# The first 12 edge tiles of a graph convolution gather raw node rows instead of table rows

**Profile.** The page is one execution under the profiler, slowest core; times in us unless marked ns, Lnnn a source line. Parts: engine busy times, 40 slices in busy tenths (PEclk is TensorE's granted clock), DMA queues, the critical chain, the costliest instruction groups (busy, mean ns, idle before and its releaser), DMA issues.

```text
span 2084.3 us, 31761 instructions
## 1 busy us (share of the span) xinstructions
PE 1555.5 (75%) x7611; PEld 1309.1 (63%) x7611; DVE 1683.0 (81%) x2038; ACT 1465.4 (70%) x1702; POOL 1533.8 (74%) x1627
## 2 busy tenths in 40 slices
PE   7778878787877778787866677676776678776766
PEld 5666666666666666666655566565665566665655
DVE  6888888888888888888867777787777788787787
ACT  3777777777777777776756777677676777676766
POOL 3777777777777777777747777777777777777775
PEclk9887878888888887888878888889787987788887
DMA  9767666676767676666647676666666666666674
GB/s 280 187 162 175 170 168 171 170 174 164 175 169 173 164 179 164 169 170 174 171 129 171 160 173 156 165 164 166 162 165 166 161 168 163 166 161 166 159 174 108
DMA packets 173117, 350.96 MB, mean 168 GB/s; under 512 B 54177, under 2 KB 86306, under 8 KB 172962
## 3 DMA queue, kind: packets, MB, share of 16 engines
q0 software_dynamic: 77376, 211.39, 39.3%
q1 hardware_dynamic: 95298, 138.99, 28.3%
q10 hardware_dynamic: 416, 0.27, 0.0%
HBM read 332.81 MB, written 17.69 MB: 168 GB/s over the span
## 4 chain that ended last, share of the span: by engine, by line
POOL 27%; issue 21%; PE 19%; DMA 16%; DVE 11%; SPq 3%; DVEq 2%; POOLq 1%; ACT 1%
POOL gathered L609 27%; PE ps L1253 12%; DMA gathered<-source_table,src_i 10%; DMA src_i<-src_cols 5%; PE ps L1274 4%; DVE work L919 3%; DVE message L930 3%; DVE work L910 2%; DVE onehot L945 2%; PE ps L1302 1%; DVEq L1035 1%; SPq L403 1%; DVE left L899 1%; PE ps L1305 1%; SPq L409 1%
## 5 line engine op out<-in xcount | busy, mean ns | idle before, releaser
L609 POOL DMA_INDIRECT gathered<-source_table,src_i x1612 | 1527.0, 947 | 535.4 <-issue 493.5
L1253 PE MATMUL ps<-right,left 128*128 128x256 f32 x3224 | 1033.1, 477 | 426.3 <-DVE message L930 415.9
L1253 PEld LDWEIGHTS ps<-right,left 128*128 128x128 f32 x3224 | 726.5, 235 | 594.0 <-DVE message L930 281.0
L696 ACT ACTIVATE ps<-work 128x1024 f32<-128x1024 f32 x404 | 414.4, 1026 | 498.2 <-DVE work L910 495.0
L910 DVE TENSOR_TENSOR work<-ps,gathered 128x1024 f32<-128x1024 f32 x404 | 490.1, 1213 | 143.5 <-DMA gathered<-source_table,src_i 107.9
L1274 PEld LDWEIGHTS ps<-onehot,message 128*128 128x128 f32 x3224 | 490.5, 220 | 34.9 <-DVE message L930 5.8
L919 DVE SCALAR_TENSOR_TENSOR work<-work,ps 128x1024 f32<-128x1024 f32 x404 | 489.0, 1210 | 28.7 <-issue 25.4
L1274 PE MATMUL ps<-onehot,message 128*128 128x64 f32 x3224 | 468.9, 296 | 4.5 <-DVE message L930 4.5
L702 ACT ACTIVATE ps<-ps 128x1024 f32<-128x1024 f32 x404 | 406.4, 1006 | 12.8
L700 ACT ACTIVATE ps<-ps 128x1024 f32<-128x1024 f32 x404 | 395.1, 978 | 0.1
L685 ACT ACTIVATE ps<-work 128x512 f32<-128x512 f32 x404 | 242.5, 600 | 79.4 <-DVE work L919 51.8
(11 more groups left out here) (83 smaller groups left out, 249.0 us busy)
## 6 DMA issues: line engine op xcount, KB each, us to landing
dst_b<-dst_row SPq DMA_DIRECT2D x136, 384.0 KB
left<-edge_feats SPq DMA_DIRECT2D x136, 384.0 KB, 4.6
gathered<-source_table,src_i POOLq DMA_INDIRECT x1612
right<-target_table SPq DMA_DIRECT2D x136, 64.0 KB
source_table<-pair_tables SPq DMA_DIRECT2D x33, 128.0 KB
target_table<-pair_tables SPq DMA_DIRECT2D x33, 128.0 KB
source_table<-gathered SPq DMA_DIRECT2D x5, 640.0 KB, 5.2
target_table<-work SPq DMA_DIRECT2D x4, 640.0 KB, 3.8
```

Source lines behind the costliest of these rows:

```text
L609: pool.indirect_dma_start(out=gathered[:, slot, k * C:(k + 1) * C], out_offset=None, in_=source_table[layer][0:nodes, :], in_offset=bass.I ...
L696: nc.scalar.activation(half, z[:, h, 0:width], ACT.Abs).then_inc(act_step, 1)
L1253: last = nc.tensor.matmul(ps[:, Z_AT[h] + k * C:Z_AT[h] + (k + 1) * C], left[:, q, e:e + P], right[:, layer, q, :], start=True, stop=True)
```

**Timings so far.**

| | before |
|---|---|
| median of 3 runs | 2088.78 us (2087.16 to 2089.16) |
| profiled execution, its own time | 2086.48 us |
| its span | 2084.3 us |
| GpSimd (POOL) busy | 1533.8 us (74%) |
| VectorE (DVE) busy | 1683.0 us (81%) |
| TensorE (PE) busy | 1555.5 us (75%) |
| ScalarE (ACT) busy | 1465.4 us (70%) |
| granted TensorE clock, share of full | 0.83 |
| first and last start of a gather (L609) | 34.1 us and 2068.8 us |
| DMA busy, 0 to 34.1 us | 0.94, 263 GB/s |
| DMA busy, 200 to 500 us | 0.69, 171 GB/s |

**Task.**

```python
def _cgconv(x, src, dst, edge_attr, Wf, bf, Ws, bs, gamma, beta, rmean, rvar):
    z = jnp.concatenate([x[dst], x[src], edge_attr], axis=-1)
    msg = jax.nn.sigmoid(z @ Wf + bf) * jax.nn.softplus(z @ Ws + bs)
    summed = jax.ops.segment_sum(msg, dst, num_segments=n)
    cnt = jax.ops.segment_sum(jnp.ones((dst.shape[0],), x.dtype), dst, num_segments=n)
    out = summed / jnp.maximum(cnt, 1.0)[:, None]
    out = (out - rmean) * jax.lax.rsqrt(rvar + BN_EPS) * gamma + beta
    return out + x
...
h = jnp.maximum(_layernorm(x, axis=-1), 0.0)    # x: 3125 x 128
x = x + two layers of _cgconv(h)
```

**Modification.** The indices of group 0 are loaded first, from ScalarE's queue. GpSimd gathers group 0's twelve tiles as raw rows of x (512 B each) into the message buffer, right behind its constants. VectorE takes their statistics, ScalarE norms and rectifies them, TensorE transposes them between the target units, and the three first quads add the product with the source weights in PSUM, so their addition becomes a copy. Group 0 has no gather from the table. The one-hots of the first two groups are spread before the first and behind the second target unit. The indices of group 2 are loaded as soon as the early rows have landed, and those of groups 3 to 5 ahead of the other loads of their step. The load of xT is put behind the first three quads' products.

```diff
@@ gpsimd
+            pool.wait_ge(src_landed[0], 16)
+            for h in range(QUADS):
+                for j in range(QUAD):
+                    pool.indirect_dma_start(
+                        out=message[:, h, j * F:(j + 1) * F], out_offset=None, in_=x_rows[0:nodes, :],
+                        in_offset=bass.IndirectOffsetOnAxis(ap=src_i[:, 0, h * QUAD + j:h * QUAD + j + 1], axis=0))\
+                        .then_inc(early_landed[h], 16)
...
+                    if layer == 0 and isinstance(g, int) and g == 0:
+                        return
...
-                        if not (isinstance(g, int) and g < 2):
+                        if not (isinstance(g, int) and g < (2 if layer else 3)):
                             pool.wait_ge(z_added, n - 5)
@@ sync
-                for g in range(2):
-                    load_sources(layer, g, g, 0)
+                load_sources(layer, 1, 1, 0)
...
+                    fresh = layer == 0 and known and g < 4
+                    if fresh and g > 0:
+                        sources(g, q, i)
...
+            for h in range(QUADS):
+                sp.wait_ge(early_landed[h], 16 * QUAD)
+            load_sources(0, 2, 0, 1)
             flag = is_sorted(sp)
...
-                sp.dma_start(xT[:, :], x_cols).then_inc(xT_landed, 16)
                 sp.wait_ge(spread_ready, 1)
                 load_targets(2, 0)
+                sp.wait_ge(z_ready, RING)
+                sp.dma_start(xT[:, :], x_cols).then_inc(xT_landed, 16)
@@ scalar
+            act.dma_start(src_i[:, 0, :], src_cols[:, 0:GROUP]).then_inc(src_landed[0], 16)
...
+            act.wait_ge(early_step, 2 * GROUP)
+            nc.scalar.activation(early_deviation[:, :], early_moments[:, :, 1], ACT.Sqrt, bias=eps[:, 0:1])\
+                .then_inc(early_sqrt, 1)
             nc.scalar.preload_act_table_set("natural_log_exp_and_others")
+            act.wait_ge(early_step, 2 * GROUP + 2)
+            for t in range(GROUP):
+                rows_t = message[:, t // QUAD, (t % QUAD) * F:(t % QUAD + 1) * F]
+                nc.scalar.activation(rows_t, rows_t, ACT.Relu, bias=early_shift[:, t:t + 1],
+                                     scale=early_rstd[:, t:t + 1]).then_inc(early_normed, 1)
+            for h in range(QUADS):
+                act.wait_ge(early_made, h + 1)
+                nc.scalar.activation(early_hT(h), ps[:, EARLY_AT:EARLY_AT + QUAD * P], ACT.Copy)\
+                    .then_inc(early_taken, 1)
@@ vector
+            for t in range(GROUP):
+                if t % QUAD == 0:
+                    dve.wait_ge(early_landed[t // QUAD], 16 * QUAD)
+                nc.vector.bn_stats(early_stats[:, t, :], message[:, t // QUAD, (t % QUAD) * F:(t % QUAD + 1) * F])\
+                    .then_inc(early_step, 1)
+            for t in range(GROUP):
+                dve.wait_ge(early_step, t + 1)
+                nc.vector.bn_aggr(early_moments[:, t, :], early_stats[:, t, :]).then_inc(early_step, 1)
             dve.wait_ge(in_window_summed, 1)
...
+                    if layer == 0 and isinstance(n, int) and n < RING:
+                        nc.vector.tensor_copy(z[:, r, 0:width], ps[:, at:at + width]).then_inc(z_added, 1)
+                        return
...
             batch_norms()
-            take_target(0)
+            spread_first(0)
+            dve.wait_ge(early_sqrt, 1)
+            nc.vector.reciprocal(early_rstd[:, :], early_deviation[:, :]).then_inc(early_step, 1)
...
+            for u in range(UNITS):
+                take_target(0, u)
+                if u == 1:
+                    spread_first(1)
@@ tensor
+                    early = layer == 0 and isinstance(n, int) and n < RING
+                    if early:
+                        pe.wait_ge(early_taken, h + 1)
...
+                        if early:
+                            last = nc.tensor.matmul(ps[:, Z_AT[h] + k * C:Z_AT[h] + (k + 1) * C],
+                                                    early_hT(h)[:, k * P:(k + 1) * P], wsrc[:, 0, :],
+                                                    start=False, stop=True)
...
+                        if layer == 0 and kind == "d" and 2 <= u + 1 <= UNITS - 1 and u <= QUADS:
+                            early_transposes(u - 1)
```

More of the change, by code:

```diff
@@ L149, in cgconv_kernel @@
         message = sb("message", [P, RING, QUAD * F])
+        early_stats = sb("early_stats", [P, GROUP, 6])
+        early_moments = sb("early_moments", [P, GROUP, 2])
+        early_deviation = sb("early_deviation", [P, GROUP])
+        early_rstd = sb("early_rstd", [P, GROUP])
+        early_shift = sb("early_shift", [P, GROUP])
         onehot = sb("onehot", [P, 2, GROUP * WINDOW])
@@ L164, in cgconv_kernel @@
         LATE_COUNT_AT = PART_AT[0]
+        EARLY_AT = 6 * BANK
         G_SUM_AT = 4 * BANK
@@ L210, in cgconv_kernel @@
         gather_open = sem("gather_open")
+        early_landed = [sem(f"early_landed{h}") for h in range(QUADS)]
+        early_step = sem("early_step")
+        early_sqrt = sem("early_sqrt")
+        early_normed = sem("early_normed")
+        early_made = sem("early_made")
+        early_taken = sem("early_taken")
         loads_open = sem("loads_open")
@@ L292, in landings, with early_hT @@
             return i + (layer * USES + 1)
+        def early_hT(h):
+            return xT[:, h * QUAD * P:(h + 1) * QUAD * P]
         def quads_of(g):
@@ L306, in rows_value @@
         def rows_value(layer, q, h, i):
+            if q == 0:
+                return i * 16 * QUAD + layer * 16 * QUAD * USES
             before = 16 * QUAD * slot_uses(q, h)
@@ L495, in group_traffic, with sources @@
             def group_traffic(layer):
+                def sources(g, q, i):
+                    for h in range(QUADS):
+                        sp.wait_ge(rows_landed[3 * q + h], rows_value(layer, q, h, i))
+                        sp.sem_inc(loads_open, 1)
+                    load_sources(layer, g + 2, q, i + 1)
                 def step(g, q, i):
@@ L514, in step @@
                         store_part(i - 1, 0, pair_tables)
[L515 to L519, removed]
+                    if more and not fresh:
+                        sources(g, q, i)
                     if layer == 0 and q == 1 and not (known and (g < 3 or g == LAST_GROUP)):
@@ L561, in _ @@
             with sp.Else():
+                sp.wait_ge(early_taken, QUADS)
                 sp.dma_start(xT[:, :], x_cols).then_inc(xT_landed, 16)
@@ L637, in _ @@
                         pool.wait_ge(sources_stored, 16 * PAIRS)
-                    run_groups(pool, gathers(layer), 2)
+                    run_groups(pool, gathers(layer), 4)
             with pool.Else():
@@ L862, in batch_norms, with take_target @@
                 dve.wait_ge(affine_step, 4)
-            def take_target(layer):
-                for u in range(UNITS):
+            def take_target(layer, only=None):
+                for u in range(UNITS) if only is None else [only]:
                     i = PLAN.index(("d", layer, u))
@@ L882, in place_nodes @@
             def place_nodes():
+                dve.wait_ge(early_taken, QUADS)
                 for at in NODE_AT:
@@ L907, in add_rows @@
                     dve.wait_ge(z_ready, n + 1)
+                    at, width = Z_AT[r], tiles * C
+                    if layer == 0 and isinstance(n, int) and n < RING:
+                        nc.vector.tensor_copy(z[:, r, 0:width], ps[:, at:at + width]).then_inc(z_added, 1)
+                        return
                     dve.wait_ge(rows_landed[s], k)
-                    at, width = Z_AT[r], tiles * C
                     nc.vector.tensor_tensor(z[:, r, 0:width], ps[:, at:at + width], gathered[:, s, 0:width], ALU.add)\
@@ L1043, in step @@
                     known = isinstance(g, int)
-                    if known and g == 0:
-                        if layer == 0:
-                            place_nodes()
+                    if known and g == 0 and layer:
                         for first in range(2):
@@ L1060, in step @@
                             softplus(n - 1, (h - 1) % RING, QUAD)
+                        if known and g + h + layer == 0:
+                            place_nodes()
                         if h == 0:
@@ L1170, in target_stages_stored, with spread_first @@
                     dve.wait_ge(stage_stored[1][s], stage_total(layer, 1, s))
-            batch_norms()
-            take_target(0)
+            def spread_first(q):
+                dve.wait_ge(dst_landed[q], 16)
+                nc.vector.tensor_scalar(left[0:WINDOW, q, :].rearrange("p (r e) -> p r e", r=THIRDS),
+                                        dst_b[:, q, :, 0:GE // THIRDS], window_ids[0:WINDOW, q:q + 1], None,
+                                        ALU.is_equal).then_inc(spread_ready, 1)
+            batch_norms()
+            spread_first(0)
+            dve.wait_ge(early_sqrt, 1)
+            nc.vector.reciprocal(early_rstd[:, :], early_deviation[:, :]).then_inc(early_step, 1)
```

(24 more changed lines are left out.)

**Estimate beforehand.** The prediction took the kernel to be bound by GpSimd issuing gathers. It summed 2088.8 - 15.0 (twelve fewer gathers) + 1 (later first table gather) + 2 (late slots or lists) = 2076.8 us, predicting 2077, range 2072 to 2084 us.

**After the run.** About level: a run takes 0.19% less time than it did.

| | before | after |
|---|---|---|
| median | 2087.75 us (19 runs, 2084.80 to 2090.19) | 2084.16 us (19 runs, 2077.05 to 2087.53) |
| ratio to before | | 0.9981, 95% interval 0.9974 to 0.9988 |
| profiled execution, its own time and span | 2086.48 and 2084.3 us | 2081.51 and 2079.6 us |
| first and last start of a table gather | 34.1 and 2068.8 us | 36.8 and 2064.8 us |
| VectorE busy | 1683.0 us | 1689.1 us |

What follows compares the result with a forecast made beforehand.

Steps and rivals of the forecast that it cites:

- GpSimd's row of gathers sets the end, and twelve fewer are worth 15.0 us: Table gathers on GpSimd: group 0's 12 leave the row at 1.25 us each, everything behind comes at most 15.0 us earlier.
- The first table gather comes 1 us later: Start of the table gathers: twelve early gathers compete with the stores of the source table, costing 1 us.
- Late compute and late lists cost 2 us: Until compute catches up with the gathers, a freed slot or list of indices may come late: 2 us.
- Compute starts some 3 us late and catches up, at 4.2 us a quad against 5.0: First products move from 40.97 to about 43.5 us; VectorE at 4.2 us a quad slowly catches GpSimd at 5.0.
- The way to the other side: Late compute never catches up, late indices stall GpSimd; 15 us paid back and 3 more, 2092 us; slower: chance 0.05.

**Why the prediction found the mechanism and missed the size.**

The main cause of the small gain: the gathers, started 12.5 us ahead, ran into lists of indices that SyncE sent too late. With xT's load out of the way and every list sent ahead of the other loads of its step, the kernel takes 0.9926 of the time before (interval 0.9913 to 0.9940), about 15 us less, against 0.9981 for the change as it stands. The same order of lists in the kernel before gives 0.9998: the early gathers make the gain, the late lists lose it.

**GpSimd's row of gathers sets the end, and twelve fewer are worth 15.0 us: right.** The pace stayed at 947 ns a gather and 1.25 us from start to start, and a lead once kept went through to the end: 4.0 us at group 8 and 4.0 at group 134.

**The first table gather comes 1 us later: too small, 2.7 us between the two profiles.** Part of the 2.7 us is TensorE's clock and not the change. From 12 to 17 us it was granted 0.91 in the profile before and 0.54 in the one after; a profile of the kernel before with only its lists reordered had 0.53 there, and its first gather started at 35.29 us instead of 34.11. Between profiles of like clock the changed kernel's first table gather comes 1.3 to 2.2 us later: 35.40 against 34.11 us at 0.91, 36.78 against 34.58 at 0.73 and 0.75, 36.79 against 35.29 at 0.54 and 0.53. That this rest comes from the early gathers, which share the DMA engines with the stores of the source table, is likely but not shown: no run was made for it.

**Late compute and late lists cost 2 us: this step failed, they cost 8.5.** The prediction named a late list as a danger and gave it 2 us, but did not follow SyncE's queue through the diff. xT's load had moved from the prologue to a place 3.3 us ahead of the list of group 3, and that list reached GpSimd 15.1 us after its issue: 6.6 us of stall. Doubling the load of xT raised the wait for it from 6.9 to 11.0 us and took the whole gain (ratio 1.0003); with xT loaded behind the next list the wait was gone (0.9959). The other 1.9 us were lost at groups 6 and 7, whose lists went behind finished products. The Trainium skill, "DMA: Bandwidth & Descriptors", section "Queues, rings and completion order", states that each DMA engine consumes a ring's descriptors in order; the trace agrees, with a 6 KB list that took 15.1 us behind 2464 KB.

**Compute starts some 3 us late and catches up, at 4.2 us a quad against 5.0: the start was right, the pace too fast.** The first products came 3.4 us later; a quad took 4.86 us. The 4.2 us was VectorE's busy time divided by the quads. With every list sent first, 37 quads took 179.8 us from addition to addition (86.31 to 266.11 us), 4.86 each; VectorE was busy for 4.22 of these, and most of its idle time went in waits for TensorE's products (12.5 us ahead of the sums, 7.2 us ahead of the additions, of 23.6). So compute gains 0.15 us a quad on GpSimd, not 0.8, and for the groups right behind the start its products stay late. A list that is loaded behind these products is late with them: 1.9 us in the change, at groups 6 and 7. With xT out of the way it was 4.3 us at group 6 alone, and with the lists of groups 6 and 7 also sent first, 6.3 us at group 8.

**The way to the other side**, lists behind finished products that stall GpSimd until all 15 us are paid back, was the right danger with too large a price: 11 of the 15 went, not 18.

Two expectations of the experiments fell as well. Moving xT alone in the kernel before cost nothing (1.0002), though 2 to 4 us were expected: the list left 6.9 us behind xT and was needed only at 64.7 us. And sending the lists of groups 6 and 7 first as well changed nothing in the time (0.9965 against 0.9959 with only xT out of the way), though 2076 us were expected, since the loss moved to the next list that was not first.

**What to carry to other kernels.**

A producer that is made to start earlier needs all its inputs earlier: list them, and for each read off what SyncE waits for and sends ahead of it, since a small list behind a bulk load waits for it: here 6 KB could be used 15.1 us after their issue behind 1632 KB and the usual loads, and within 9.1 us of their issue with the 1632 KB out of the way. Put small loads that the bounding engine needs ahead of the bulk, in every step and not only in the first ones: here half the lead was lost at the first step without it. Take an engine's pace from the distance between its starts where it works unhindered, not from its busy time; and subtract the two traces' starts group by group, which shows where a gain is lost even where the waits name the wrong engine. Compare the granted clock of the two stretches before a difference in them is put down to the change.

**What the runs showed of the hardware.**

GpSimd's own pace differed between the profiles by as much as this change is worth. In the profile after, 1600 gathers took 1515.1 us; with xT's load moved they took 1518.9 us, 949 ns instead of 947 a gather, in the slowest of five runs (2084.69 us; median 2080.02). The kernel before took 1527.0 us for 1612 gathers, and with its lists reordered 1530.2. Each program left one profile, so whether the program or the execution makes the difference is not shown. With xT's load moved the lead shrinks from 7.5 us at group 8 to 5.1 at group 66: about 1 us goes in longer gaps ahead of groups 10, 11 and 13 (1.75, 1.49 and 1.51 us from start to start instead of 1.25), the rest in the slower pace.

TensorE's clock in the prologue differed between profiles. From 12 to 17 us the kernel before was granted 0.91 and the kernel after 0.54, near the lower level of 1.2 GHz (columns: stretch, length, busy us of PE, PEld, DVE, ACT, POOL with counts, PEclk, DMA share, GB/s; before first):

```profile
12.00:17.00 5.00, 4.78 (x27) 4.34 (x27) 4.93 (x31) 1.62 (x4) 0.00 (x0) 0.91 1.07 221
```

```profile
12.00:17.00 5.00, 5.00 (x16) 4.18 (x17) 4.93 (x31) 1.19 (x3) 3.78 (x5) 0.54 1.10 214
```

After, TensorE had been idle for 0.95 us ahead of the transposes at 11.86 us; before, for 0.23 us ahead of those at 12.26. The low clock is no part of the change: one profile of the changed kernel with its loads reordered had 0.91 in this stretch, and the kernel before with its lists reordered, whose program is the same up to there, had 0.53. In that one the last store of the source table was issued 1.28 us later than in the profile before (28.71 us against 27.43), and the first gather started 1.18 us later.
